# Nine feed-forward tiles as 18 small steps beside the graph units of a decoder layer

## The chip, the core and the metric

The kernel runs on one core of one Trainium2 chip. Its engines work side by side and wait for each other through semaphores: TensorE (PE, its weight loads PEld), VectorE (DVE), ScalarE (ACT), GpSimd (POOL) and SyncE (SP), which issues nearly all transfers. The metric is the device time of one execution in microseconds.

## The reference, cut to what matters

A decoder layer on 4 sequences of 256 tokens, 256 wide. Three parts, each added to its input and normed: causal attention (16 heads of 16), a two-layer graph attention over the 256 nodes of each sequence (8 heads of 32), and a mixture of experts. The last is the one whose work is moved:

```python
routing = softmax(x @ gate_w.T); rw, sel = top_k(routing, 4); rw = rw / rw.sum()
for each of 16 experts:      out += (silu(x @ gw.T) * (x @ uw.T)) @ dw.T * comb[:, e]     # 176 wide
shared = silu(x @ sgw.T) * (x @ suw.T) @ sdw.T                                            # 704 wide
x = layernorm(x + out + sigmoid(x @ shared_gate_w.T) * shared)
```

All is float32. Where that matters, an operand is split into a rounded part and its rest (`_hi`, `_lo`), and a product is three matmuls.

## The kernel before, in words

The program is written out by hand, engine by engine; each engine runs its instructions in order. A graph **unit** is one node tile of one pair of heads: 8 blocks (sequence and layer) of 8 units, 64 units in all. The main loop of every engine runs over **slots** 0 to 76; tables at the head of the file (`NORM_AT`, `SPLIT_AT`, `GATES_AT` and others) say in which slot a piece of attention, of the router or of the weight preparation stands beside the units.

In slot n, PE turns unit n-1's weights (`turn_alpha`, four transposes, L925), spreads node scores for two units (`spread`, L913) and every fourth slot weighs features (`weigh_features`, L941). VectorE adds the mask and takes minima for unit n+1 (`mask_and_min`, L1292) and copies the transposes of unit n-1 out of PSUM (`turned_alpha`, L1300). ScalarE does unit n's exponentials (L596) and unit n+2's leaky ramp (L587). Once per block come a division (`divide`, L1306 to L1311), the layer's end (`layer_out`, L1316 and, after layer 1, a residual and its moments), a turned copy (`turned_layer_out`, L1332 and L1333), and for the next block node scores (L878, back through L886 and L1284) and node features (L895, L899).

The feed-forward part treats the 16 experts and the shared one as 28 tiles of 128 hidden columns, and the 1024 tokens as two halves of 512. A **step** is one tile for one half: six gate and six up matmuls of 512 columns (`gate_up`, L1014), SiLU on ScalarE (`silu`, L626), on VectorE the product with up and that with the gates of the tokens (`hidden`, L1391, L1394), a rounding on ScalarE (`round_hidden`, L632), the rest on VectorE (L1398) and twelve down matmuls of 256 columns (`down`, L1032), which add up in PSUM over all tiles. Steps begin in slot 63 (`FFN_AT`) and go on after the last slot: the first half's tiles first, since its tokens are done first. A tile's weights are loaded (384 KB) and split by POOL (`split_gate_up` and `split_down`, L453 to L455) once per **load**: 46 loads for 56 steps, since ten loads serve both halves. Three slots hold split weights; the first three loads are split in slots 49, 53 and 57. The gates go to DRAM and come back as rows, broadcast over partitions (`load_gates`), in SP's queue with the weight loads.

The first half's gates are made in slots 40 to 48 (`center_logits`, `best_experts`, `share_gates`, L1342 to L1381), the second half's in slots 72 to 76.

```python
AHEAD = 18
FFN_AT = UNITS - 1
LOADS = [(j, (0,)) for j in range(AHEAD)]
for j in range(AHEAD, NF):
    LOADS += [(j, (0, 1))] + [(k, (1,)) for k in range(2 * (j - AHEAD) - 2, 2 * (j - AHEAD)) if k >= 0]
FFN = [(w, j, c) for w, (j, cs) in enumerate(LOADS) for c in cs]
```

Of the kernel before, what the change touches and what calls it, by code (L numbers as in the profile page):

```python
# [5 lines left out]
B, T, D = 4, 256, 256  # L6
P = 128
# [38 lines left out]
NORM_AT = {7: 1, 26: 2, 39: 3}  # L46
# [31 lines left out]
AHEAD = 18  # L78
FFN_AT = UNITS - 1
LOADS = [(j, (0,)) for j in range(AHEAD)]  # L80
for j in range(AHEAD, NF):
    LOADS += [(j, (0, 1))] + [(k, (1,)) for k in range(2 * (j - AHEAD) - 2, 2 * (j - AHEAD)) if k >= 0]
FFN = [(w, j, c) for w, (j, cs) in enumerate(LOADS) for c in cs]
LAST = {w: n for n, (w, j, c) in enumerate(FFN)}
# [5 lines left out]
def ffn_bank(n):  # L90

    return 6 if n >= 3 and n % 2 else 4


def bank_free(n):

    return n if n < 3 else 0 if n == 3 else n - 1

# [31 lines left out]
def decoder_layer(nc, xT, x, ctxT, wqkvT, bqkv, woT, bo, W0f, W0r, A0, b0, W1f, W1r, A1, b1,  # L130
# [8 lines left out]
    with ctx:  # L139
# [158 lines left out]
        def _(sp):  # L298
# [28 lines left out]
            def load_gates(n):  # L327

                w, j, c = FFN[n]
                if n >= GSL:  # L330
                    sp.wait_ge(S["c_used"], n - GSL + 1)
                cols = slice(c * CHUNK, (c + 1) * CHUNK)
                e, first = experts(j)
                done = S[f"cb_loaded{n % GSL}"]
                sp.dma_start(cb[0:first, n % GSL, :], gates[e:e + 1, cols].partition_broadcast(first)).then_inc(done, 16)
                if first < P:
                    sp.dma_start(cb[first:P, n % GSL, :],
                                 gates[e + 1:e + 2, cols].partition_broadcast(P - first)).then_inc(done, 16)
# [24 lines left out]
            store_gates(0)  # L363
            for w in range(WSL, 2 * WSL):
                load_hidden(w)
            sp.wait_ge(S["z_ready"], UNITS // 2)
            for n in range(GSL):
                load_gates(n)
            for n in range(GSL, len(FFN)):
                w = FFN[n - GSL][0]  # L370
                if n == AHEAD + 1:
                    store_gates(1)
# [9 lines left out]
        def _(pool):  # L382
# [108 lines left out]
            for n in range(SLOTS):  # L491
                if n > FFN_AT:
                    w = n - FFN_AT - 1 + WSL
# [19 lines left out]
                if n in SPLIT_AT:  # L513
                    pool.wait_ge(S["st_ready"], 8 * B)
                    pool.wait_ge(S["pv_done"], 4 * B)
                    pool.wait_ge(S["lr_done"], n)
# [3 lines left out]
            for w in range(SLOTS - FFN_AT - 1 + WSL, len(LOADS)):  # L520
# [10 lines left out]
        def _(act):  # L531
# [122 lines left out]
            for n in range(SLOTS):  # L654
# [47 lines left out]
        def _(pe):  # L702
# [293 lines left out]
            def gate_up(n):  # L996
                w, j, c = FFN[n]
                slot = w % WSL
                pe.wait_ge(S["w_split"], w + 1)
                if n == 0:  # L1000
                    pe.wait_ge(S["lr_done"], UNITS)
                    pe.wait_ge(S["aT_ready"], UNITS - 1)
                elif n == 3:
                    pe.wait_ge(S["aT_ready"], UNITS)
                    pe.wait_ge(S["gacc_copied"], len(BLOCKS))
                for which, used, ready in ((0, "silu_done", "g_ready"), (1, "u_used", "u_ready")):
                    bank = ffn_bank(n) + which
                    if bank_free(n):
                        pe.wait_ge(S[used], bank_free(n))
                    s = 0  # L1010
                    for k in range(KD):
                        cols = slice((2 * which + k) * P, (2 * which + k + 1) * P)
                        for lhs, a in ((whi[:, slot, cols], x2T_hi), (whi[:, slot, cols], x2T_lo), (wlo(slot, cols), x2T_hi)):
                            mm = pe.matmul(PS[:, bank, :], lhs, a[:, k, c * CHUNK:(c + 1) * CHUNK],  # L1014
                                           start=(s == 0), stop=(s == 3 * KD - 1))
# [3 lines left out]
            def down(n):  # L1019
                w, j, c = FFN[n]  # L1020
                slot, cols = w % WSL, slice(4 * P, WJ)
                first = n == 0 if c == 0 else n == AHEAD + 1
# [5 lines left out]
                for t in range(CHUNK // P):  # L1028
                    bank, out_cols = 2 * c + t // 2, slice((t % 2) * D, (t % 2 + 1) * D)
                    for s, (a, wd) in enumerate(((hid_hi, whi[:, slot, cols]), (hid_lo, whi[:, slot, cols]),  # L1030
                                                 (hid_hi, wlo(slot, cols)))):
                        mm = pe.matmul(PS[:, bank, out_cols], a[:, n % 2, t * P:(t + 1) * P], wd,  # L1032
# [52 lines left out]
            for n in range(SLOTS):  # L1085
# [63 lines left out]
                if n in TURN_GATES_AT:  # L1149
                    turn_gates(TURN_GATES_AT[n])  # L1150
                if n >= FFN_AT:
                    gate_up(n - FFN_AT)
# [481 lines left out]
```

## Time and profile before

| | us |
|---|---|
| three runs | 625.89, 630.61, 636.57 |
| their median | 630.61 |
| the profiled execution | 624.95 |
| its span in the trace | 623.2 |

| engine | busy us | share of the span |
|---|---|---|
| PE | 516.9 | 83% |
| VectorE | 384.5 | 62% |
| ScalarE | 253.7 | 41% |
| POOL | 248.7 | 40% |

The shares are means over stages that differ: attention and graph units of the first sequences (to about 300 us), the last graph units (to 365 us), the feed-forward tail. How full an engine was is read from a table of stretches, and what ends a wait from the instructions in order of time, where a bracket behind a row gives the idle time before it and the instruction that ended it.

### The profile page before, as it was taken

How to read it: one execution, taken by the hardware profiler on the slowest of the kernel's cores; microseconds unless marked ns; L12 is line 12 of the kernel's file. 1: busy time of each engine (PE TensorE's matmuls, PEld its weight loads, DVE VectorE, ACT ScalarE, POOL GpSimd, SP SyncE). 2: the span in 40 equal slices, each digit the busy share in tenths (PEclk: the TensorE clock that was granted, in tenths of full speed). 3: DMA queues.
4: the chain of work that ended last, by engine and by line, in shares of the span. 5: the costliest groups of instructions: out<-in, count | busy, mean ns of one | idle time of the engine just before them, and what ended most of it. 6: DMA issues, size and time to landing. Idle time of an engine off the chain costs nothing.

```text
span 623.2 us, 9127 instructions
## 1 busy us (share of the span) xinstructions
PE 516.9 (83%) x3148; PEld 400.7 (64%) x3148; DVE 384.5 (62%) x861; ACT 253.7 (41%) x612; POOL 248.7 (40%) x371
## 2 busy tenths in 40 slices
PE   5788569578769887687697689899999999999993
PEld 3556345456346565455465468787888888888882
DVE  2671733866476338555887767768875555555566
ACT  2235236282354444385854844242232322332230
POOL 4952012300052000040013026687966676666741
PEclk9899657787776676688756789899999999999998
DMA  8000000100000000002001222344454344334402
GB/s 216 16 20 3 17 2 1 34 1 2 3 0 2 0 18 1 4 1 76 2 6 48 54 58 84 127 135 139 136 161 137 114 139 141 120 129 144 154 25 67
DMA packets 20356, 39.50 MB, mean 63 GB/s; under 512 B 3428, under 2 KB 5670, under 8 KB 20312
## 3 DMA queue, kind: packets, MB, share of 16 engines
q1 hardware_dynamic: 19220, 37.19, 19.5%
q10 hardware_dynamic: 1092, 1.74, 0.9%
q8 instruction: 25, 0.41, 0.3%
q14 instruction: 19, 0.16, 0.1%
HBM read 37.67 MB, written 1.12 MB: 62 GB/s over the span
## 4 chain that ended last, share of the span: by engine, by line
PE 62%; DVE 19%; ACT 7%; issue 6%; DMA 3%; POOL 2%; SPq 1%; ACTq 0%; POOLq 0%; DVEq 0%
PE PS L1014 21%; PE PS L1032 10%; PE PS L925 4%; PE PS L941 4%; PE PS L895 3%; ACT al L596 2%; PE PS L760 2%; DVE negm L1214 2%; PE PS L834 2%; PE PS L899 2%; PE PS L860 2%; DVE al L1292 2%; DVE aT L1300 1%; PE PS L787 1%; PE PS L810 1%
## 5 line engine op out<-in xcount | busy, mean ns | idle before, releaser
L1014 PE MATMUL PS<-x2T_hi,q3T 128*128 128x512 f32 x284 | 106.2, 400 | 1.0 <-DVE aT L1300 1.0
L632 ACT ACTIVATE hid_hi<-qk 128x512 fp32r<-128x512 f32 x56 | 35.5, 633 | 141.9 <-DVE qk L1394 141.9
L1014 PE MATMUL PS<-x2T_lo,q3T 128*128 128x512 f32 x224 | 89.1, 398 | 0.0
L1398 DVE TENSOR_TENSOR hid_lo<-qk,hid_hi 128x512 fp32r<-128x512 f32 x56 | 59.4, 1061 | 43.0 <-ACT hid_hi L632 43.0
L925 PE MATMUL PS<-identf,al 128*128 128x128 f32 x256 | 54.3, 352 | 30.9 <-ACT al L596 29.5
L596 ACT ACTIVATE al<-al,gmin 128x256 f32<-128x256 f32 x128 | 63.5, 500 | 35.6 <-DVE gmin L1292 35.6
L441 POOL TENSOR_SCALAR_AFFINE_SELECT pT<-pT 128x512 f32<-128x512 f32 x32 | 22.2, 696 | 135.2 <-ACT pT L563 135.1
L1032 PE MATMUL PS<-q3T,hid_hi 128*128 128x256 f32 x284 | 70.2, 282 | 2.9 <-DVE hid_lo L1398 2.9
L455 POOL TENSOR_TENSOR k3T<-pT,q3T 128x512 fp32r<-128x512 f32 (+1 forms) x62 | 68.2, 1099 | 5.0
L1292 DVE CUSTOM_DVE_ANT_0 al<-al,mk 128x256 f32<-128x256 f32 x128 | 52.8, 450 | 24.7 <-ACT al L587 24.6
L925 PEld LDWEIGHTS PS<-identf,al 128*128 128x128 f32 x256 | 39.8, 182 | 42.5 <-ACT al L596 34.7
L1014 PE MATMUL PS<-x2T_hi,k3T 128*128 128x512 f32 x164 | 65.4, 399 | 0.0
L587 ACT ACTIVATE al<-PS,own 128x256 f32<-128x256 f32 x128 | 52.8, 465 | 27.7 <-PE PS L913 27.7
L1391 DVE TENSOR_TENSOR t<-PS,t 128x512 f32<-128x512 f32 x56 | 38.5, 688 | 41.3 <-PE PS L1014 41.2
L454 POOL CAST q3T<-pT 128x256 fp32r<-128x256 f32 (+1 forms) x92 | 48.2, 524 | 38.8 <-ACT al L587 38.8
L1032 PE MATMUL PS<-q3T,hid_lo 128*128 128x256 f32 x224 | 63.0, 281 | 0.0
L1014 PEld LDWEIGHTS PS<-x2T_hi,q3T 128*128 128x128 f32 x284 | 54.0, 190 | 12.0 <-issue 1.7
L453 POOL TENSOR_TENSOR idle_p<-mhalf 128x1 f32<-128x1 f32 x86 | 32.8, 381 | 71.0 <-PE PS L1032 43.5
L1300 DVE COPY aT<-PS 128x512 f32<-128x512 f32 x64 | 43.8, 685 | 20.1 <-PE PS L925 20.1
L1032 PEld LDWEIGHTS PS<-q3T,hid_hi 128*128 128x128 f32 x284 | 50.4, 189 | 6.0 <-DVE hid_lo L1398 3.6
L1014 PEld LDWEIGHTS PS<-x2T_lo,q3T 128*128 128x128 f32 x224 | 42.6, 190 | 7.7
L1394 DVE TENSOR_TENSOR qk<-onehot,t 128x512 f32<-128x512 f32 x56 | 45.5, 813 | 1.9
(217 smaller groups left out, 1014.3 us busy)
## 6 DMA issues: line engine op xcount, KB each, us to landing
pT<-in_ffnW SPq DMA_DIRECT2D x46, 384.0 KB, 3.1
onehot<-gates SPq DMA_DIRECT2D x28, 256.0 KB, 3.9
onehot<-gates SPq DMA_DIRECT2D x8, 224.0 KB, 3.3
onehot<-gates SPq DMA_DIRECT2D x8, 192.0 KB, 3.3
onehot<-gates SPq DMA_DIRECT2D x8, 160.0 KB, 3.4
xT_sb<-in_xT SPq DMA_DIRECT2D x4, 256.0 KB, 2.9
xres<-in_x SPq DMA_DIRECT2D x4, 256.0 KB, 2.7
onehot<-gates SPq DMA_DIRECT2D x8, 128.0 KB, 3.4
```

Source lines behind the costliest of these rows:

```text
L454: chain.link(pool.tensor_copy(whi[:, slot, cols], wraw[:, slot, cols]))
L455: pool.tensor_tensor(wlo(slot, cols), wraw[:, slot, cols], whi[:, slot, cols].bitcast(f32), ALU.subtract).then_inc(S[done], 1)
L587: ins = act.activation(al[:, n % ALS, r, :], PS[:, 4, r * T:(r + 1) * T], ACT.Prelu, scale=0.2, alpha=5.0, bias=own[:, g % 2, c:c + 1])
L596: ins = act.activation(a, a, ACT.Exp, scale=-1.0, bias=gmin[:, g % 2, t * GH + h:t * GH + h + 1], accum_out=gsum[:, g % 2, t, h:h + 1])
L925: mm = pe.transpose(PS[:, 5 + n % 2, a * P:(a + 1) * P], al[:, n % ALS, a // 2, m * P:(m + 1) * P], identf[:])
L1014: mm = pe.matmul(PS[:, bank, :], lhs, a[:, k, c * CHUNK:(c + 1) * CHUNK], start=(s == 0), stop=(s == 3 * KD - 1))
L1032: mm = pe.matmul(PS[:, bank, out_cols], a[:, n % 2, t * P:(t + 1) * P], wd, start=(first and s == 0 and t % 2 == 0), stop=(last and s == 2 ...
L1292: ins = dve.tensor_tensor_reduce(out=a, in0=a, in1=mk[:, g % 2, t, :], scale=1.0, scalar=3.4e38, op0=ALU.add, op1=ALU.min, accum_out=gmin[ ...
L1300: dve.tensor_copy(aT[:, n % ATS, :, :], PS[:, 5 + n % 2, :].rearrange("p (a c) -> p a c", c=P)).then_inc(S["aT_ready"], 1)
L1391: dve.tensor_tensor(hu[:, buf, :], PS[:, ffn_bank(n) + 1, :], sg[:, buf, :], ALU.mult).then_inc(S["u_used"], 1)
L1394: dve.tensor_tensor(hid[:, buf, :], cb[:, n % GSL, :], hu[:, buf, :], ALU.mult).then_inc(S["c_used"], 1)
L1398: dve.tensor_tensor(hid_lo[:, buf, :], hid[:, buf, :], hid_hi[:, buf, :].bitcast(f32), ALU.subtract).then_inc(S["hid_ready"], 1)
```

## The change

Nine tiles of the first half are done as 18 small steps of 256 tokens in slots 44 to 61; the other 47 steps keep their form and begin in slot 63 as before. A small step has six gate and six up matmuls of 256 columns into the two halves of one PSUM bank (2), so the next small step's gate and up wait for `u_used` of the one before. Its SiLU is computed as half the gate times (1 + tanh of half the gate): tanh on ScalarE, two products on VectorE in place of one. Gate and up of step m stand in PE's slot 44 + m, its down matmuls (six) in slot 47 + m. Nine loads serve these steps, and the other steps need 45, of which two serve both halves: 54 loads for 46. Their first three splits move to slots 40, 41 and 43, and the first half's gates to slots 39 to 43. The mask of sequence 2 moves from slot 26 to 27.

```diff
-NORM_AT = {7: 1, 26: 2, 39: 3}
+NORM_AT = {7: 1, 27: 2, 39: 3}
-SPLIT_AT = {49: 0, 53: 1, 57: 2}
-TURN_LOGITS_AT = {40: 0, 72: 1}
-CENTER_AT = {41: 0, 72: 1}
-GATE_EXP_AT = {41: 0, 73: 1}
-BEST_AT = {45: 0, 73: 1}
-GATES_AT = {46: 0, 74: 1}
-TURN_GATES_AT = {48: 0, 76: 1}
+SPLIT_AT = {40: 0, 41: 1, 43: 2}
+TURN_LOGITS_AT = {39: 0, 72: 1}
+CENTER_AT = {40: 0, 72: 1}
+GATE_EXP_AT = {40: 0, 73: 1}
+BEST_AT = {41: 0, 73: 1}
+GATES_AT = {42: 0, 74: 1}
+TURN_GATES_AT = {43: 0, 76: 1}
...
+EARLY, AHEAD = 9, NF - 2
+SMALL = 2 * EARLY
+FFN_AT, SMALL_AT = UNITS - 1, 44
+LOADS = [(j, (0,)) for j in range(AHEAD)] + [(AHEAD, (0, 1))] + [(j, (1,)) for j in range(AHEAD - 2)]
+LOADS += [(NF - 1, (0, 1)), (AHEAD - 2, (1,)), (AHEAD - 1, (1,))]
+FFN = [(w, LOADS[w][0], 0, g) for w in range(EARLY) for g in range(2)]
+FFN += [(w, j, c, None) for w, (j, cs) in enumerate(LOADS) if w >= EARLY for c in cs]
...
+SHIFT = FFN_AT - SMALL
...
+def bank_free(n):
+
+    return n if n < SMALL + 3 else 0 if n == SMALL + 3 else n - 1
...
             def silu(n):
...
+                if n < SMALL:
+                    act.activation(sg[:, n % 2, at], PS[:, 2, 0:T], ACT.Tanh, scale=0.5).then_inc(S["silu_done"], 1)
...
             def gate_up(n):
...
+                    target = PS[:, 2, which * T:(which + 1) * T] if n < SMALL else PS[:, ffn_bank(n) + which, :]
                     if bank_free(n):
-                        pe.wait_ge(S[used], bank_free(n))
+                        pe.wait_ge(S["u_used" if n < SMALL else used], bank_free(n))
...
+                if SMALL_AT <= n < SMALL_AT + SMALL:
+                    gate_up(n - SMALL_AT)
                 if n >= FFN_AT:
-                    gate_up(n - FFN_AT)
-                if n > FFN_AT + 1:
-                    down(n - FFN_AT - 2)
+                    gate_up(n - SHIFT)
+                if n >= SMALL_AT + 3:
+                    down(n - SMALL_AT - 3)
...
+            def gated(n):
...
+                dve.wait_ge(S["silu_done"], n + 1)
+                if n < SMALL:
+                    chain.link(dve.scalar_tensor_tensor(hu[:, buf, at], sg[:, buf, at], 1.0, PS[:, 2, T:2 * T],
+                                                        ALU.add, ALU.mult))
+                    dve.scalar_tensor_tensor(hu[:, buf, at], PS[:, 2, 0:T], 0.5, hu[:, buf, at],
+                                             ALU.mult, ALU.mult).then_inc(S["u_used"], 1)
...
+                dve.wait_ge(S[f"cb_loaded{n % GSL}"], 16 * gate_loads(n))
+                dve.tensor_tensor(hid[:, buf, at], gate_rows(n), hu[:, buf, at], ALU.mult).then_inc(S["c_used"], 1)
...
+            def rest(n):
...
+                dve.wait_ge(S["hid_rounded"], n + 1)
+                dve.tensor_tensor(hid_lo[:, buf, at], hid[:, buf, at], hid_hi[:, buf, at].bitcast(f32),
+                                  ALU.subtract).then_inc(S["hid_ready"], 1)
...
+                if SMALL_AT + 2 <= n < SMALL_AT + 2 + SMALL:
+                    rest(n - SMALL_AT - 2)
+                if SMALL_AT < n <= SMALL_AT + SMALL:
+                    gated(n - SMALL_AT - 1)
```

On PE before, from the transposes of unit 55 to those of unit 57 and the weighted features behind them (L925 the transposes, L913 the spread, L941 the features):

```order
L925 MATMUL PS<-identf,al 128x128 [waits aT_ready,alpha_ready]
L925 MATMUL PS<-identf,al 128x128 x3
L913 MATMUL PS<-nsT,onehot 128x256 [waits lr_done]
L913 MATMUL PS<-nsT,onehot 128x256
L925 MATMUL PS<-identf,al 128x128 [waits aT_ready,alpha_ready]
L925 MATMUL PS<-identf,al 128x128 x3
L941 MATMUL PS<-aT,feat 32x256 [waits aT_ready]
L941 MATMUL PS<-aT,feat 32x256 x7
```

On PE now, the piece between the transposes of two neighbouring units there (L1051 gate and up of a small step, here its up half; L1071 the down matmuls of the step three before; L958 the next unit's transposes):

```order
L1051 MATMUL PS<-x2T_hi,q3T 128x256 [waits u_used]
L1051 MATMUL PS<-x2T_lo,q3T 128x256
L1051 MATMUL PS<-x2T_hi,q3T 128x256 x2
L1051 MATMUL PS<-x2T_lo,q3T 128x256
L1051 MATMUL PS<-x2T_hi,q3T 128x256
L1071 MATMUL PS<-q3T,hid_hi 128x256 [waits wd_split,hid_ready]
L1071 MATMUL PS<-q3T,hid_lo 128x256
L1071 MATMUL PS<-k3T,hid_hi 128x256
L1071 MATMUL PS<-q3T,hid_hi 128x256
L1071 MATMUL PS<-q3T,hid_lo 128x256
L1071 MATMUL PS<-k3T,hid_hi 128x256
L958 MATMUL PS<-identf,al 128x128 [waits aT_ready,alpha_ready]
```

A unit's transposes, which stood behind the last unit's spread or features, now stand behind twelve gate and up matmuls and six down matmuls. On VectorE before, one unit there (L1292 mask and minimum, whose second row reads its accumulator; L1300 the copy of the transposes):

```order
L1292 ISA al,gmin<-al,mk 128x256 [waits lr_done]
L1292 ISA gmin 128x1
L1292 ISA al,gmin<-al,mk 128x256
L1292 ISA gmin 128x1
L1300 COPY aT<-PS 128x512 [waits gpv_done,aT_ps]
```

And now, one unit (L1333 and L1341 are the former L1292 and L1300; L1450 the rest of an older step, L1433 and L1435 the two products, L1442 that with the gates):

```order
L1333 ISA al,gmin<-al,mk 128x256 [waits lr_done]
L1333 ISA gmin 128x1
L1333 ISA al,gmin<-al,mk 128x256
L1333 ISA gmin 128x1
L1341 COPY aT<-PS 128x512 [waits gpv_done,aT_ps]
L1450 TENSOR_TENSOR hid_lo<-qk,hid_hi 128x256 [waits hid_rounded,down_done]
L1433 SCALAR_TENSOR_TENSOR t<-t,PS 128x256 [waits silu_done]
L1435 SCALAR_TENSOR_TENSOR t<-PS,t 128x256 [waits dve_step]
L1442 TENSOR_TENSOR qk<-wqkv_sb,t 128x256 [waits cb_loaded3,u_used]
```

The copy of a unit's transposes now stands ahead of the products that release `u_used`, in the same unit.

## Rows read from the trace of the kernel before

**Rows 1.** The page, chain that ended last: share of the span by line.

```profile
PE PS L1014 21%; PE PS L1032 10%; PE PS L925 4%; PE PS L941 4%; PE PS L895 3%; ACT al L596 2%; PE PS L760 2%; DVE negm L1214 2%; PE PS L834 2%; PE PS L899 2%; PE PS L860 2%; DVE al L1292 2%; DVE aT L1300 1%; PE PS L787 1%; PE PS L810 1%
```

**Rows 2.** Stretches: us; PE, PEld, DVE, ACT, POOL busy; clock, DMA share, GB/s.

```profile
296.00:307.60 11.60, 7.35 (x45) 5.26 (x46) 10.26 (x36) 9.90 (x34) 0.00 (x0) 0.74 0.01 2
307.60:365.10 57.50, 45.50 (x260) 32.38 (x258) 44.60 (x143) 36.56 (x119) 10.21 (x13) 0.67 0.14 40
365.10:405.00 39.90, 36.87 (x206) 30.71 (x207) 28.09 (x38) 14.18 (x22) 25.81 (x39) 0.96 0.28 90
433.00:607.00 174.00, 174.00 (x990) 151.77 (x989) 106.55 (x129) 50.73 (x84) 119.63 (x184) 1.00 0.41 127
```

**Rows 3.** PE in order of time, one step of the tail: start, duration, instruction.

```profile
470.06 0.40 PE L1014 MATMUL PS<-x2T_hi,q3T 128*128 128x512 f32 x1
...
472.85 0.28 PE L1032 MATMUL PS<-q3T,hid_hi 128*128 128x256 f32 x1
...
474.28 0.40 PE L1014 MATMUL PS<-x2T_hi,q3T 128*128 128x512 f32 x1
```

**Rows 4.** PE in order of time, graph units of slots 45 to 59.

```profile
308.56 1.07 PE L941 MATMUL PS<-aT,feat 128*32 128x256 f32 x16
309.56 0.28 PE L878 MATMUL PS<-w1h,ghT_hi 128*128 128x16 f32 x1
...
313.16 0.41 PE L895 MATMUL PS<-w1h,ghT_hi 128*128 128x256 f32 x1
...
314.61 0.41 PE L895 MATMUL PS<-w1l,ghT_hi 128*128 128x256 f32 x1
...
315.46 0.41 PE L895 MATMUL PS<-w1h,ghT_hi 128*128 128x256 f32 x1
...
317.76 1.05 PE L925 MATMUL PS<-identf,al 128*128 128x128 f32 x4
...
351.33 0.66 PE L925 MATMUL PS<-identf,al 128*128 128x128 f32 x4 [0.32 <-ACT al L596]
```

**Rows 5.** VectorE in order of time, graph units of slots 42 to 61.

```profile
302.27 0.24 DVE L1306 RECIPROCAL grec<-gsum 128x16 f32<-128x16 f32 x1
...
303.61 0.42 DVE L1292 CUSTOM_DVE_ANT_0 al<-al,mk 128x256 f32<-128x256 f32 x1
...
304.30 0.69 DVE L1300 COPY aT<-PS 128x512 f32<-128x512 f32 x1
304.90 0.68 DVE L1316 SCALAR_TENSOR_TENSOR gy<-gneg,gy 128x512 f32<-128x512 f32 x1
...
312.38 0.20 DVE L1351 TENSOR_REDUCE r_s<-o_sb 128x4 f32<-128x64 f32 x1
...
328.14 1.48 DVE L1292 CUSTOM_DVE_ANT_0 al<-al,mk 128x256 f32<-128x256 f32 x1
...
353.50 0.68 DVE L1316 SCALAR_TENSOR_TENSOR gy<-gneg,gy 128x512 f32<-128x512 f32 x1
...
356.09 0.42 DVE L1292 CUSTOM_DVE_ANT_0 al<-al,mk 128x256 f32<-128x256 f32 x1
...
359.04 0.69 DVE L1332 CAST x2T_hi<-PS 128x512 fp32r<-128x512 f32 x1 [0.61 <-PE PS L965]
...
360.37 0.41 DVE L1292 CUSTOM_DVE_ANT_0 al<-al,mk 128x256 f32<-128x256 f32 x1
```

**Rows 6.** Stretches in which VectorE makes the first half's gates.

```profile
312.38:313.92 1.54, 1.54 (x8) 1.19 (x6) 1.37 (x11) 0.52 (x2) 0.00 (x0) 0.50 0.00 0
315.22:319.46 4.24, 3.60 (x15) 2.74 (x13) 3.90 (x14) 1.46 (x5) 2.34 (x3) 0.50 0.00 0
```

**Rows 7.** POOL in order of time: a split beside the units, one in the tail.

```profile
328.02 1.32 POOL L455 TENSOR_TENSOR k3T<-pT,q3T 128x512 fp32r<-128x512 f32 x1
...
417.65 0.19 POOL L453 TENSOR_TENSOR idle_p<-mhalf 128x1 f32<-128x1 f32 x1 [0.35 <-PE PS L1032]
```

**Rows 8.** VectorE in order of time: the norm ahead of sequence 2's mask.

```profile
227.97 0.74 DVE L1258 TENSOR_SCALAR x<-resid,meanvar,rstd 128x256 f32<-128x256 f32 x2 [0.83 <-POOL rstd L446]
```

More of the change, by code:

```diff
@@ L72, in project_bank, with step_columns, buffer_free @@
     return piece if i == 0 else (6, 7, 6)[piece] if i == 1 else 3
[L78 to L84, printed above, removed]
+EARLY, AHEAD = 9, NF - 2
[5 more added lines that the diff above has]
+FFN += [(w, j, c, None) for w, (j, cs) in enumerate(LOADS) if w >= EARLY for c in cs]
+LAST = {step[0]: n for n, step in enumerate(FFN)}
+SECOND = min(n for n, step in enumerate(FFN) if step[2] == 1)
+SHIFT = FFN_AT - SMALL
 WSL, GSL = 3, 4
 OUT_STEP = max(n for n, step in enumerate(FFN) if step[2] == 0) + 2
[L90 to L97, printed above, removed]
+def step_columns(n):
+    g = FFN[n][3]
+    if g is None:
+        return slice(0, CHUNK), slice(0, CHUNK)
+    return slice(g * T, (g + 1) * T), slice(n // 2 % 2 * T, (n // 2 % 2 + 1) * T)
+def buffer_free(n):
+    return n - 3 if n < SMALL else n - 1
 def experts(j):
@@ L363, in _ @@
             store_gates(0)
+            for n in range(GSL):
+                load_gates(n)
             for w in range(WSL, 2 * WSL):
                 load_hidden(w)
-            sp.wait_ge(S["z_ready"], UNITS // 2)
-            for n in range(GSL):
-                load_gates(n)
             for n in range(GSL, len(FFN)):
                 w = FFN[n - GSL][0]
-                if n == AHEAD + 1:
+                if n == SECOND:
                     store_gates(1)
@@ L515, in _ @@
                     pool.wait_ge(S["pv_done"], 4 * B)
-                    pool.wait_ge(S["lr_done"], n)
+                    pool.wait_ge(S["z_ready"], n // 2)
                     split_gate_up(SPLIT_AT[n])
                     split_down(SPLIT_AT[n])
-            for w in range(SLOTS - FFN_AT - 1 + WSL, len(LOADS)):
+            for w in range(SLOTS - FFN_AT - 1 + EARLY + WSL, len(LOADS)):
                 split_gate_up(w)
@@ L996, in gate_up @@
             def gate_up(n):
-                w, j, c = FFN[n]
+                w, j, c, g = FFN[n]
                 slot = w % WSL
@@ L1013, in gate_up @@
                         for lhs, a in ((whi[:, slot, cols], x2T_hi), (whi[:, slot, cols], x2T_lo), (wlo(slot, cols), x2T_hi)):
-                            mm = pe.matmul(PS[:, bank, :], lhs, a[:, k, c * CHUNK:(c + 1) * CHUNK],
-                                           start=(s == 0), stop=(s == 3 * KD - 1))
+                            mm = pe.matmul(target, lhs, a[:, k, tokens], start=(s == 0 and (which == 0 or n >= SMALL)),
+                                           stop=(s == 3 * KD - 1), skip_group_check=True)
                             s += 1
@@ L1027, in down @@
                     pe.wait_ge(S["combT_ready"], c + 1)
-                for t in range(CHUNK // P):
+                here, at = step_columns(n)
+                for t in range(here.start // P, here.stop // P):
                     bank, out_cols = 2 * c + t // 2, slice((t % 2) * D, (t % 2 + 1) * D)
+                    rows = slice(at.start + t * P - here.start, at.start + (t + 1) * P - here.start)
                     for s, (a, wd) in enumerate(((hid_hi, whi[:, slot, cols]), (hid_lo, whi[:, slot, cols]),
                                                  (hid_hi, wlo(slot, cols)))):
-                        mm = pe.matmul(PS[:, bank, out_cols], a[:, n % 2, t * P:(t + 1) * P], wd,
+                        mm = pe.matmul(PS[:, bank, out_cols], a[:, n % 2, rows], wd,
                                        start=(first and s == 0 and t % 2 == 0), stop=(last and s == 2),
@@ L1516, in _ @@
                     turned_gates(TURN_GATES_AT[n])
-            for n in range(SLOTS - FFN_AT - 1, len(FFN)):
+            for n in range(SLOTS - SHIFT - 1, len(FFN)):
                 hidden(n)
```

87 lines of the change are left out of this document (51 added, 36 removed).

## The prediction

> **What bounds the kernel now.** I read three views, in this order. The chain of waits says which lines set the end: the feed-forward matmuls of lines 1014 and 1032 lead it with 21% and 10% [rows 1]. The table by stretches says where each engine is full [rows 2]. From 433 to 607 us PE is busy 174.00 of 174.00 us at a granted clock of 1.00: the tail is PE's, and a 512-token step is one period of 4.22 us, from 470.06 to 474.28, of which the twelve 256-column down matmuls take 1.43 us, 0.119 each [rows 3]. From 307.60 to 365.10 us run graph units 44 to 63: VectorE 44.60, PE 45.50 of 57.50 us, clock 0.67, so neither is full. I then read that stretch instruction by instruction for what a unit passes between engines [rows 4, 5].
>
> **What goes.** Nine steps leave the tail: 9 x 4.22 = 38.0 us [rows 3]. The head of the tail, with the last graph block in it, and its end keep their order, so I take no more off. Eight more weight loads come in (54 for 46), and most tail steps now have a load each. POOL's two splits of a load fit into a step: at one load a step it still waited 0.35 us for PE [rows 7]. That prices the loads at 0; at worst the 0.35 us are lost on each of the 24 steps between the two double loads, 8 us. I take 1.
>
> **What comes: a loop of two engines.** Eighteen small steps stand in the units. In a unit PE now issues twelve gate and up matmuls, six down matmuls of an older step, and then the next unit's four transposes. VectorE copies those transposes out, does the older step's rest, and then the two products that free the one PSUM bank. Gate and up of the next step wait for the second product. So everything named runs one after the other, once per unit; only the mask-and-minimum, the gate product, ScalarE and the spread lie beside it. Prices at 2.4 GHz: 18 matmuls at 0.119 are 1.43 + 0.71 us [rows 3], the transposes 0.66 [rows 4], the copy 0.60 (304.30 to 304.90), the rest 0.34 and two products 0.42 each. The trace has none of these three; their nearest row is the 128x256 mask-and-minimum, 0.42 us long and 0.34 from one start to the next [rows 5]. Sum: 4.58 us. At 1.2 GHz a 256-column matmul starts every 0.212 us (314.61 to 315.46, four of them) and the transposes take 1.05 [rows 4]: 2.55 + 1.28 + 1.05 + 1.78 = 6.66 us. Hand-overs are left out. Eighteen loops, the first three without down matmuls and the first without a rest, take 80.0 us at 2.4 and 115.7 at 1.2.
>
> **The graph's own work in those units** adds to the loop where it lies in it. Twice, weighted features (1.00, 308.56 to 309.56) and node scores until they are back on PE (2.82, 309.56 to 312.38) take the place of the 0.60 copy: 2 x 3.2 [rows 4, 5]. Twice, node features, 4.60 at 1.2 GHz (313.16 to 317.76) and half of that at 2.4, outlast VectorE's 1.78: 1.0 in all at 2.4, 5.6 at 1.2 [rows 4]. On VectorE stand two divisions of 1.34 (302.27 to 303.61), layer ends of 0.68 and 2.59 (353.50 to 356.09) and two turned copies of 1.33 (359.04 to 360.37) [rows 5]. That is 16.1 us at 2.4; at 1.2, with weighted features twice as long, 22.7.
>
> **POOL beside it.** Nine loads are split in these units now, three before. A mask-and-minimum that began during POOL's 1.32 us subtraction took 1.48 us instead of 0.42 [rows 5, 7]. Six more loads with two subtractions each cost 0 if all of them meet VectorE waiting, and 12 x 1.06 = 12.7 us if each holds a step of the loop. VectorE waits for over a third of a loop, so I take 2. By the Trainium skill, SBUF — State Buffer, "Who interferes with whom", a VectorE instruction with two SBUF inputs and a GpSimd one that reads SBUF exclude each other for the whole instruction, casts too; by it the upper end would be the nearer, and the forecast 661.
>
> **Sum.** The stretch: 80.0 + 16.1 + 2 = 98.1 us at 2.4 for 57.5 now, +40.6; at 1.2 140.4, +82.9. The first half's gates move ahead of it: 1.54 + 4.24 us [rows 6], put where VectorE was busy 10.26 of 11.60 us [rows 2]. At most 1.3 hide there: +4.5; nothing or 5.8 are the ends. Batch 2's mask a slot later saves the 0.8 us that VectorE waited for POOL's rstd [rows 8]; if the wait only moves, 0. The earlier splits (slots 40 to 43) I cost at 0, since POOL had nothing to do there [rows 2]; held up, they would delay the first small step, once. The transfers too: the first gate rows are fetched while unit 44 runs; later ones (eighteen fetches of half rows for nine whole ones) and the weight loads stand alternately in SP's queue, where a load that waits for POOL's down split holds back the gate rows of a step two or three units later, so it costs something only from there on, and the DMA engines were 14% busy [rows 2]. Tanh and rounding run on ScalarE while PE is in its down matmuls and transposes; late, they would hold the two products. Together: 40.6 + 4.5 - 0.8 - 38.0 + 1 = +7.3 us with all loops at 2.4, +49.6 with all at 1.2.
>
> **The clock chooses between them.** It was 0.67 in these units with PE busy 79% of the time, and 0.96 in the 40 us after it with 92% [rows 2]. In the new loop PE has work for 2.8 of 4.58 us at 2.4 and 4.9 of 6.66 at 1.2, in denser groups than now but with a gap of 1.8 us in every unit, and longer ones at divisions and layer ends, so nearer to the first. I take a clock of 0.75 to 0.8, half the time or three loops in five at 2.4: 7.3 + 0.4 x 42.3 = +24 us. On the profiled execution's 624.95 us that gives **650** (rounded up for the hand-overs). The shown runs have their median 5.7 us above that execution; I don't add it, since they spread over more.
>
> **Rivals.**
> - *All loops at 2.4* (0.20): 624.95 + 7.3 = 632 us, no change. For it: the clock stays at 1.00 through the tail, and eighteen matmuls a unit fill much of PE's idle time; against it: PE still idles nearly two fifths of each loop. The Trainium skill, TensorE: Matmul & The Clock Gate, "What's actually happening", says that throttled is the default and activity releases it; by that rule the added matmuls would lift the clock of the whole stretch, and the trace's 0.96 with PE at 92% speaks for it, its 0.67 at 79% against.
> - *All at 1.2* (0.12): 675 us. For it the 0.67; against it that groups of 4.9 us are as dense as the tail's.
> - *VectorE is the bound and the steps hide in PE's idle time* (0.08), the faster side. VectorE's work in a unit is 0.69 + 0.60 + 0.34 + 3 x 0.42 = 2.89 us [rows 5]; 18 of them, VectorE's 8.6 us of graph work and 2 for POOL make 62.6 us: +5.1 + 4.5 - 0.8 - 38.0 + 1 = -28, or 597 us. It needs the next unit's transposes not to queue behind the step, and they do; for it speaks only that ScalarE and VectorE run units ahead at places. It decides where a loop falls below 4.2 us (no change) or 3.5 (2% faster).
> - *The tail doesn't shrink by all nine steps* (0.06): with a load a step POOL or the transfers set the pace and 0.35 us are lost on all 41 steps that bring one; +14 us, 664. Against it stands POOL's wait [rows 7].
>
> **Chances and range.** The forecast has 0.54, with 638 to 668 as its own range. A measurement of this kernel tells about 2%, 12.6 us, from no change, so slower begins at 643. Slower: 0.50 of the forecast's 0.54, with 0.12 and 0.06: 0.68. Within 2%: 0.18 of the first rival and 0.04 of the forecast: 0.22. Faster: 0.08 and 0.02 of the first rival: 0.10. Low and high, 630 and 672, take in the forecast, most of the first rival and the last one.
>
> **What would show it.** Right: after a unit's step, transposes that start straight behind the down matmuls; VectorE's copy ended by the transposes in each unit, with over 1.5 us of idle before it; gate matmuls whose idle time is ended by line 1435's product; about 18 x 5.4 us and 115 to 120 us from the first small step to the first large one; tail steps still 4.22 us. Wrong: a loop under 4.2 us, a granted clock near 1.0 or 0.6 in the units, tail steps over 4.3 us, or a first small step that waits for gate rows.

## The result and the profile after

The change makes the kernel slower: 662.29 us median (655.55 to 663.44, 4 runs) against 630.43 of the kernel before in the same session, a ratio of 1.0508, 95% interval 1.0405 to 1.0612. The profiled execution of the changed kernel took 662.75 us; its span is 661.01 us, 37.8 over the profiled one of before. The loss lies mainly in one stretch, which grew by 57.0 us while the tail gave back 35.9. The places are the end of the first spread, the starts of the transposes of units 36 and 43 and of the first 512-token step, and the end of the last gate matmul:

| part of the span, us | before | after | difference |
|---|---|---|---|
| start to the first spread's end | 52.02 | 58.49 | +6.5 |
| to unit 36 | 230.40 | 231.64 | +1.2 |
| units 36 to 43 (first half's gates) | 22.98 | 30.69 | +7.7 |
| unit 43 to the first 512-token step | 59.68 | 116.70 | +57.0 |
| 512-token steps (56, now 47) | 241.59 | 205.74 | -35.9 |
| the rest | 16.54 | 17.74 | +1.2 |

The table by stretches of the changed kernel answers to [rows 2]; its columns are the same. The second row is the stretch of the small steps, the third the tail.

```profile
290.00:320.60 30.60, 18.17 (x121) 12.30 (x120) 23.39 (x74) 15.15 (x50) 10.90 (x14) 0.72 0.11 40
320.80:437.50 116.70, 80.96 (x578) 72.36 (x576) 69.61 (x201) 50.76 (x157) 29.40 (x52) 0.86 0.20 60
437.50:661.00 223.50, 209.48 (x1182) 181.16 (x1182) 151.49 (x211) 64.80 (x108) 172.33 (x258) 0.97 0.41 131
```

In the small steps PE is busy 69% of the time and VectorE 60%: two engines that both wait, at a granted clock of 0.86 where it was 0.67 before. The costliest groups on the page say for whom (out, in, count, busy us, mean ns, idle before and what ended it). Two groups of the changed kernel, and the copy of the transposes in the kernel before:

```profile
L1051 PE MATMUL PS<-x2T_hi,q3T 128*128 128x512 f32 (+1 forms) x348 | 122.1, 385 | 34.7 <-DVE t L1435 32.1
L1341 DVE COPY aT<-PS 128x512 f32<-128x512 f32 x64 | 43.9, 686 | 54.2 <-PE PS L958 54.2
...
L1300 DVE COPY aT<-PS 128x512 f32<-128x512 f32 x64 | 43.8, 685 | 20.1 <-PE PS L925 20.1
```

Gate matmuls waited 32.1 us for the second product of line 1435, and VectorE's copy of the transposes waited 54.2 us for PE, which was 20.1 before. One unit shows both ends of it. PE in order of time, from the gate matmuls of one small step to those of the next:

```profile
391.12 0.35 PE L1051 MATMUL PS<-x2T_hi,q3T 128*128 128x256 f32 x1 [2.19 <-DVE t L1435]
...
392.61 0.28 PE L1071 MATMUL PS<-q3T,hid_hi 128*128 128x256 f32 x1
...
393.33 0.60 PE L958 MATMUL PS<-identf,al 128*128 128x128 f32 x4
...
396.24 0.36 PE L1051 MATMUL PS<-x2T_hi,q3T 128*128 128x256 f32 x1 [2.07 <-DVE t L1435]
```

VectorE in the same unit:

```profile
393.96 0.69 DVE L1341 COPY aT<-PS 128x512 f32<-128x512 f32 x1 [1.84 <-PE PS L958]
394.57 0.73 DVE L1450 TENSOR_TENSOR hid_lo<-qk,hid_hi 128x256 fp32r<-128x256 f32 x1
395.22 0.41 DVE L1433 SCALAR_TENSOR_TENSOR t<-t,PS 128x256 f32<-128x256 f32 x1
395.67 0.42 DVE L1435 SCALAR_TENSOR_TENSOR t<-PS,t 128x256 f32<-128x256 f32 x1
396.12 0.43 DVE L1442 TENSOR_TENSOR qk<-wqkv_sb,t 128x256 f32<-128x256 f32 x1
```

Read the two together: PE stands still for the 2.07 us before 396.24, VectorE for the 1.84 us before its copy. One loop is 391.12 to 396.24, 5.12 us, at a granted clock of 1.00: gate and up 1.49, down 0.72, transposes 0.63, copy 0.61, rest 0.65, products and hand-over 1.02. The rest takes 0.65 from start to start here since POOL subtracts beside it:

```profile
393.75 1.27 POOL L478 TENSOR_TENSOR q3T<-pT,q3T 128x512 fp32r<-128x512 f32 x1
```

The tail answers to [rows 3]: a step is 4.22 us as it was, 523.53 to 527.75.

```profile
523.53 0.40 PE L1051 MATMUL PS<-x2T_hi,q3T 128*128 128x512 f32 x1
...
527.75 0.40 PE L1051 MATMUL PS<-x2T_hi,q3T 128*128 128x512 f32 x1
```

### The profile page after: what moved, and what is told of

Same layout as the page of the kernel before. It is cut to its first block, busy times and chain, and to the rows that moved or that the text cites. A ratio compares the mean times of both kernels' runs of the same rounds, so it can differ in the third digit from the quotient of the medians.

```text
span 661.0 us, 9525 instructions
## 1 busy us (share of the span) xinstructions
PE 529.1 (80%) x3256; PEld 418.5 (63%) x3256; DVE 398.6 (60%) x906; ACT 256.7 (39%) x630; POOL 280.3 (42%) x419
## 4 chain that ended last, share of the span: by engine, by line
PE 60%; DVE 22%; issue 8%; ACT 4%; DMA 2%; POOL 2%; SPq 1%; ACTq 0%; POOLq 0%; DVEq 0%
PE PS L1051 23%; PE PS L1071 10%; PE PS L958 3%; PE PS L928 3%; PE PS L793 2%; PE PS L867 2%; PE PS L974 2%; DVE aT L1341 2%; DVE al L1333 2%; DVE negm L1255 2%; DVE hid_lo L1450 2%; PE PS L843 2%; PE PS L932 1%; PE PS L820 1%; DMA bo_sb<-in_bo 1%
## 5 line engine op out<-in xcount | busy, mean ns | idle before, releaser
L1051 PE MATMUL PS<-x2T_hi,q3T 128*128 128x512 f32 (+1 forms) x348 | 122.1, 385 | 34.7 <-DVE t L1435 32.1
L661 ACT ACTIVATE hid_hi<-qk 128x512 fp32r<-128x512 f32 (+1 forms) x65 | 37.2, 573 | 161.6 <-DVE qk L1442 161.6
L1051 PEld LDWEIGHTS PS<-x2T_hi,q3T 128*128 128x128 f32 x348 | 68.6, 201 | 48.5 <-issue 39.0
L1051 PE MATMUL PS<-x2T_lo,q3T 128*128 128x512 f32 (+1 forms) x260 | 98.7, 380 | 0.0
L476 POOL TENSOR_TENSOR idle_p<-mhalf 128x1 f32<-128x1 f32 x102 | 43.9, 430 | 115.1 <-PE PS L1071 54.0
L1450 DVE TENSOR_TENSOR hid_lo<-qk,hid_hi 128x512 fp32r<-128x512 f32 (+1 forms) x65 | 57.9, 891 | 37.5 <-ACT hid_hi L661 37.5
L478 POOL TENSOR_TENSOR k3T<-pT,q3T 128x512 fp32r<-128x512 f32 (+1 forms) x72 | 77.0, 1070 | 5.8
L1071 PE MATMUL PS<-q3T,hid_hi 128*128 128x256 f32 x300 | 75.4, 291 | 2.0 <-DVE hid_lo L1450 2.0
L619 ACT ACTIVATE al<-al,gmin 128x256 f32<-128x256 f32 x128 | 63.5, 500 | 34.7 <-DVE gmin L1333 34.7
L1341 DVE COPY aT<-PS 128x512 f32<-128x512 f32 x64 | 43.9, 686 | 54.2 <-PE PS L958 54.2
L958 PE MATMUL PS<-identf,al 128*128 128x128 f32 x256 | 51.2, 336 | 23.6 <-ACT al L619 22.3
L1333 DVE CUSTOM_DVE_ANT_0 al<-al,mk 128x256 f32<-128x256 f32 x128 | 53.8, 457 | 21.7 <-ACT al L610 21.5
L1051 PE MATMUL PS<-x2T_hi,k3T 128*128 128x512 f32 (+1 forms) x172 | 66.2, 385 | 0.0
L1071 PE MATMUL PS<-q3T,hid_lo 128*128 128x256 f32 x224 | 64.9, 290 | 0.0
L1071 PEld LDWEIGHTS PS<-q3T,hid_hi 128*128 128x128 f32 x300 | 55.4, 198 | 4.7 <-DVE hid_lo L1450 2.6
L958 PEld LDWEIGHTS PS<-identf,al 128*128 128x128 f32 x256 | 38.4, 175 | 30.9 <-ACT al L619 25.7
L1051 PEld LDWEIGHTS PS<-x2T_lo,q3T 128*128 128x128 f32 x260 | 53.1, 204 | 6.6
L477 POOL CAST q3T<-pT 128x256 fp32r<-128x256 f32 (+1 forms) x108 | 56.7, 525 | 0.0
L1442 DVE TENSOR_TENSOR qk<-onehot,t 128x512 f32<-128x512 f32 x47 | 45.5, 968 | 1.6
```

What stands on the lines that cost most here:

```text
L476: pool.tensor_tensor(idle_p[:], mhalf[:, 0:1], mhalf[:, 0:1], ALU.mult)
L477: chain.link(pool.tensor_copy(whi[:, slot, cols], wraw[:, slot, cols]))
L478: pool.tensor_tensor(wlo(slot, cols), wraw[:, slot, cols], whi[:, slot, cols].bitcast(f32), ALU.subtract).then_inc(S[done], 1)
L619: ins = act.activation(a, a, ACT.Exp, scale=-1.0, bias=gmin[:, g % 2, t * GH + h:t * GH + h + 1], accum_out=gsum[:, g % 2, t, h:h + 1])
L958: mm = pe.transpose(PS[:, 5 + n % 2, a * P:(a + 1) * P], al[:, n % ALS, a // 2, m * P:(m + 1) * P], identf[:])
L1051: mm = pe.matmul(target, lhs, a[:, k, tokens], start=(s == 0 and (which == 0 or n >= SMALL)), stop=(s == 3 * KD - 1), skip_group_check=True)
```

## The experiments

The theory: the order of two in-order queues, TensorE's and VectorE's, makes the loop, and the loop makes the stretch long. A stretch that is given below by its length alone runs from the first small step to the first 512-token step: 114.7 us in the change. Rivals: VectorE has too much work, the one PSUM bank with its long wait is enough, or PE's clock.

**VectorE's order alone.** Rest and products go ahead of the copy of the transposes:

```diff
+                if SMALL_AT + 2 <= n < SMALL_AT + 2 + SMALL:
+                    rest(n - SMALL_AT - 2)
+                if SMALL_AT < n <= SMALL_AT + SMALL:
+                    gated(n - SMALL_AT - 1)
                 if 0 < n <= UNITS:
                     turned_alpha(n - 1)
...
                     center_logits(CENTER_AT[n])
-                if SMALL_AT + 2 <= n < SMALL_AT + 2 + SMALL:
-                    rest(n - SMALL_AT - 2)
-                if SMALL_AT < n <= SMALL_AT + SMALL:
-                    gated(n - SMALL_AT - 1)
```

> Only VectorE's order changes: the rest and the products of a small step stand ahead of the copy of the unit's transposes. Theory: the down matmuls and transposes (1.37 us at 2.4 GHz) run on PE while ScalarE and VectorE do tanh and products, the loop is again about 2.9 us and VectorE's sum the bound: 75-85 us for the stretch, 622-634 in all. Rival 1 (amount of PE work and clock): 654-668. Rival 2 (the one PSUM bank): 654-668.

Measured: 630.62 us (625.3 to 636.8, 10 runs), ratio to the kernel before 1.0009, interval 0.9972 to 1.0046. The same instructions with four lines moved are 32 us shorter than the change. The stretch is 87.5 us, where 75 to 85 was expected. VectorE in two units of it:

```profile
365.44 0.42 DVE L1433 SCALAR_TENSOR_TENSOR t<-t,PS 128x256 f32<-128x256 f32 x1 [0.41 <-ACT t L652]
365.89 0.42 DVE L1435 SCALAR_TENSOR_TENSOR t<-PS,t 128x256 f32<-128x256 f32 x1
366.35 0.43 DVE L1442 TENSOR_TENSOR qk<-wqkv_sb,t 128x256 f32<-128x256 f32 x1
366.69 0.68 DVE L1341 COPY aT<-PS 128x512 f32<-128x512 f32 x1
...
368.57 0.42 DVE L1433 SCALAR_TENSOR_TENSOR t<-t,PS 128x256 f32<-128x256 f32 x1 [0.17 <-ACT t L652]
```

The loop is 3.13 us (365.44 to 368.57), the copy waits for nothing, and what ends VectorE's short waits is ScalarE's tanh. Two such units by stretches:

```profile
364.30:370.60 6.30, 5.87 (x48) 5.49 (x48) 5.28 (x14) 4.80 (x16) 3.53 (x6) 1.00 0.30 90
```

PE is busy 5.87 of 6.30 us: the loop of two engines is gone, and in the plain units PE is nearly full. One bank and all of VectorE's work allow 3.13 us, and both this unit and the one of 5.12 us above ran at a granted clock of 1.00, so none of the three rivals makes the loop. From unit 43 to the first 512-token step PE is not the one full engine:

```profile
313.00:402.50 89.50, 72.98 (x577) 65.77 (x577) 77.48 (x201) 51.87 (x160) 31.09 (x52) 0.93 0.26 78
```

VectorE is busy 77.48 us of it and PE 72.98, and PE's waits end on VectorE: 7.6 us ahead of gate matmuls, 6.2 at the ends of blocks. Part of the gain can be the clock's: 12.2 us of these 89.5 ran at 1.2 GHz, 31.8 of 116.7 in the change. How much of the 32 us that is was not separated.

**TensorE's order alone.** Each step's matmuls go behind the next unit's transposes and spread:

```diff
                 if n + 2 < UNITS and n % 2 == 0:
                     spread(n // 2 + 1)
+                if SMALL_AT < n <= SMALL_AT + SMALL:
+                    gate_up(n - SMALL_AT - 1)
+                if SMALL_AT + 4 <= n <= SMALL_AT + SMALL:
+                    down(n - SMALL_AT - 4)
...
-                if SMALL_AT <= n < SMALL_AT + SMALL:
-                    gate_up(n - SMALL_AT)
                 if n >= FFN_AT:
                     gate_up(n - SHIFT)
-                if n >= SMALL_AT + 3:
+                if n >= SMALL_AT + SMALL:
                     down(n - SMALL_AT - 3)
```

> Only PE's order changes: a small step's gate, up and down matmuls stand behind the next unit's transposes and spread instead of ahead of them. Theory (the loop gate/up - down - transposes - copy - rest - products costs the units their time): the transposes and the copy leave the loop, which becomes gate/up 1.43 + tanh about 0.5 + two products 0.9 = 2.9 us at 2.4 GHz, about VectorE's own 2.9. The stretch from the first small step to the first large one falls from 115 us to 75-83, the time from 662 to 622-632. Rival 1 (the units pay for the amount of added PE work at a low clock, in whatever order): within 8 us of the change, 654-668. Rival 2 (the one PSUM bank, gate/up waiting for the products, is the whole loss): as rival 1, since that wait stays.

Measured: 640.62 us (635.72 to 646.79, 4 runs), ratio 1.0115 (1.0039 to 1.0192). That is 21.7 us under the change, where 30 to 40 were expected; the profiled execution is the longest of the four, and its stretch is 96.7 us. Its units show why: ScalarE, in order of time:

```profile
385.24 0.41 ACT L661 ACTIVATE hid_hi<-qk 128x256 fp32r<-128x256 f32 x1
387.37 0.38 ACT L652 ACTIVATE t<-PS 128x256 f32<-128x256 f32 x1 [1.71 <-PE PS L1051]
387.65 0.50 ACT L619 ACTIVATE al<-al,gmin 128x256 f32<-128x256 f32 x1
```

and PE's next transposes:

```profile
388.78 0.66 PE L958 MATMUL PS<-identf,al 128*128 128x128 f32 x4 [0.75 <-ACT al L619]
```

The tanh of a step stands ahead of the next unit's exponentials. It waits 1.71 us for gate and up, the exponentials wait behind it, and the transposes for them: a third queue, 3.5 to 4.1 us from transposes to transposes at the full clock. I had not followed ScalarE's.

**ScalarE's order as well.** In three kernels the tanh (and the rounding) went behind the next unit's exponentials:

```diff
                 if n < UNITS:
                     exps(n)
+                if SMALL_AT + 2 <= n < SMALL_AT + 2 + SMALL:
+                    round_hidden(n - SMALL_AT - 2)
+                if SMALL_AT < n <= SMALL_AT + SMALL:
+                    silu(n - SMALL_AT - 1)
...
-                if SMALL_AT < n <= SMALL_AT + SMALL:
-                    round_hidden(n - SMALL_AT - 1)
-                if SMALL_AT <= n < SMALL_AT + SMALL:
-                    silu(n - SMALL_AT)
```

With TensorE's order:

> The TensorE-first version (transposes ahead of gate/up and down) with ScalarE's exponentials ahead of the tanh. In the version without ScalarE's change the loop went transposes 0.41, gate and up 1.4 to 1.6, wait and tanh 0.4, exponentials 1.0, next transposes: 3.7 to 4.1 us at 2.4 GHz. Theory A (that loop through ScalarE held it): the exponentials come right behind their mask, and a unit costs VectorE's 3.1 us or TensorE's 2.9 to 3.2: stretch 78 to 84 instead of 96.7, time 620 to 628 instead of 640.6. Rival B (the products behind VectorE's copy hold it, as the change's own order does): 635 to 642.

Measured: 631.66 us, but from 621.76 to 639.65 in four runs, without a ratio; stretch 88.4. The same kernel again, in more runs:

> The version with the transposes ahead on TensorE and the exponentials ahead on ScalarE once more, in more rounds, since its four runs lay between 621.8 and 639.7 us and left no ratio. Theory A (the granted clock of an execution sets where in that span a run lies: 621.8 at a mean of 0.870, 639.7 at 0.836): again two groups, the mean clock of the shorter runs over 0.86, a median of 625 to 638. Rival (the long runs were disturbed ones): nearly all between 620 and 627, and a ratio under 0.995.

Measured: 638.29 us (631.88 to 643.29, 6 runs), ratio 1.0114 (1.0055 to 1.0173). The rival fell, and theory A missed too: five of the six lay together, the median is just over its 638, and the shortest run had a mean clock of 0.853, not over 0.86. Only its order holds: the longest run had 0.826. The ten runs of the two kernels, which are one program, have a median of 638.15 us, so rival B of the first expectation (635 to 642, the products behind VectorE's copy) came out rather than A: in the first of the two traces PE still waits 12.4 us for the second product, with TensorE's order alone 10.0. The stretch from unit 43 to the first large step, in the first of the two:

```profile
313.00:403.80 90.80, 74.49 (x579) 66.12 (x577) 72.98 (x201) 50.66 (x160) 29.70 (x52) 0.93 0.25 77
```

and in the second:

```profile
319.60:416.60 97.00, 80.03 (x578) 71.08 (x577) 72.93 (x201) 50.62 (x160) 29.91 (x52) 0.87 0.24 72
```

VectorE does 72.98 and 72.93 us in both; PE's time grows from 74.49 to 80.03 with the lower clock. The loop through ScalarE was real but small: at the full clock plain units take 3.06 to 4.03 us from gate matmuls to gate matmuls in both traces, and 3.44 to 4.19 in the version with TensorE's order alone, some 2 us for all of them. The rest of the shorter stretch goes with the clock that an execution gets, and between the medians, 640.62 and 638.15, the runs overlap.

With VectorE's order:

> The VectorE-first version with ScalarE's order changed as well: a small step's tanh now stands behind the next unit's exponentials instead of ahead of them (and the rounding with it). What was seen in the version with VectorE's order alone: the exponentials began 0.28 us after the tanh in every unit, and the tanh waited 1.4 to 2.2 us for gate and up, so the transposes of a unit still waited for the step before. Theory A (the waits go round through ScalarE too): without that the loop is gate/up 1.43 + tanh 0.3 + products 0.9, under what VectorE does in a unit (0.84 + 0.60 + 0.33 + 0.90 + 0.42 = 3.1 us), so the stretch from slot 43 to the first large step falls from 87.5 to 78 to 83 us and the time from 630.6 to 621 to 627. Rival B (VectorE is already the bound with its products ahead, ScalarE's place is slack): 628 to 633.

Measured: 635.28 us (627.67 to 639.68, 10 runs), ratio 1.0046 (1.0001 to 1.0091), stretch 90.1. A's gain did not come; the time is even 2.3 us over B's range. In the plain units PE was at 5.87 of 6.30 us already, and at the ends of blocks it waits for VectorE, so a shorter path through ScalarE had little to give. B named VectorE as the bound: it is the fuller engine over the stretch (77.48 us to 72.98 with VectorE's order alone), though not in the plain units.

With all three:

> All three orders at once: transposes ahead of gate/up and down on TensorE, rest and products ahead of the copy of the transposes on VectorE, exponentials ahead of the tanh on ScalarE. If queue order alone made the change slow, a unit now costs VectorE's own work, 3.1 us, and the graph's own work some 14 to 16 us in the stretch: 18 x 3.2 + 15 = 73 us, against 59.7 of the kernel before and 36 less in the tail: 612 to 620. Rival (the clock: a fuller stretch is granted less than the 0.86 to 0.93 seen so far, and TensorE at 1.2 GHz needs 5.5 us per unit): 622 to 632, with a granted clock under 0.75 in the stretch.

Measured: 639.45 us (637.42 to 643.03, 4 runs), ratio 1.0166 (1.0108 to 1.0224), stretch 95.3, clock 0.84: my expectation missed by 20 us. Plain units at the full clock take 3.06 to 4.04 us, no better than the 3.06 to 3.74 with VectorE's order alone, and VectorE meets POOL:

```profile
386.41 1.29 DVE L1444 TENSOR_TENSOR qk<-wqkv_sb,t 128x256 f32<-128x256 f32 x1
...
386.14 1.28 POOL L478 TENSOR_TENSOR q3T<-pT,q3T 128x512 fp32r<-128x512 f32 x1
```

The gate product took 1.29 us instead of 0.43. Twelve of the eighteen were held so, 7.3 us in all; with VectorE's order alone it was ten, 6.8 us, so POOL does not tell the two kernels apart. The clock does: 30.9 us of the stretch from unit 43 on ran at 1.2 GHz here, 12.2 there, and of the 17.7 us between the two profiled executions 8.6 lie in that stretch and 8.7 ahead of unit 36, where both run the same instructions. So the lower clock speaks for the rival, though it stayed above the 0.75 that the rival named. How much of the 20 us is POOL's was not separated. The 15 us for the graph's own work were too few as well: with VectorE's order alone the stretch is 87.5 us for eighteen plain units of 3.1 to 3.7.

**The gates' early slots alone.** The kernel before with the change's slots for the first half's gates and splits, without small steps:

```diff
-SPLIT_AT = {49: 0, 53: 1, 57: 2}
...
-GATES_AT = {46: 0, 74: 1}
-TURN_GATES_AT = {48: 0, 76: 1}
+SPLIT_AT = {40: 0, 41: 1, 43: 2}
...
+GATES_AT = {42: 0, 74: 1}
+TURN_GATES_AT = {43: 0, 76: 1}
...
```

> The kernel before with the first half's gates in slots 39 to 43 and the first three weight splits in slots 40, 41 and 43, without small steps. Theory: this part of the change costs 4.5 us (0 to 7) ahead of unit 44, of which some comes back later, where the gates stood beside node features: 630-637. Rival (the moved gates and splits are a good part of the loss): 640 or more.

Measured: 635.05 us (627.93 to 642.0, 10 runs), ratio 1.006 (1.0009 to 1.0111). Units 36 to 43 take 29.61 us, +6.6, and from unit 43 to the first 512-token step it takes 56.31, -3.4: half of the price comes back in the slots that no longer hold the gates.

**Fewer tiles, the change's order.** Five tiles early, beside units 52 to 61:

```diff
-EARLY, AHEAD = 9, NF - 2
+EARLY, AHEAD = 5, NF - 2
...
-FFN_AT, SMALL_AT = UNITS - 1, 44
+FFN_AT, SMALL_AT = UNITS - 1, 52
```

> Five tiles instead of nine as small steps, in slots 52 to 61; gates and splits as in the change. Theory (each unit with a step pays, each tile gives back 4.22 us): ten loops instead of eighteen; the units from slot 52 on cost about 32 us more than before, the earlier gates 5, the tail gives back 21: 644-650. Rival (a fixed cost of having small steps at all, such as gates, splits and transfers): 654 or more. If the loss were in the tail (a load per step), it would stay too: 655-663.

Measured: 650.06 us (649.77 to 652.9, 4 runs), ratio 1.0301 (1.0253 to 1.0349). Unit 43 to the first large step is 91.4 us, 31.8 over the kernel before for ten small steps: 3.2 us each, as in the change (57.0 for eighteen, 3.2). The cost goes by steps; in both, the gates' 3.4 us are gone from that part.

**Fewer tiles, VectorE's order, late gates.** The same two numbers in the kernel with VectorE's order alone, and the first half's gates where they were before the change:

```diff
-SPLIT_AT = {40: 0, 41: 1, 43: 2}
...
-GATES_AT = {42: 0, 74: 1}
-TURN_GATES_AT = {43: 0, 76: 1}
+SPLIT_AT = {47: 0, 49: 1, 51: 2}
...
+GATES_AT = {46: 0, 74: 1}
+TURN_GATES_AT = {48: 0, 76: 1}
```

> Five tiles early (ten small steps beside units 52 to 61) with rest and products ahead of VectorE's copy, and the first half's gates in the slots that they had before the change (41 to 48). Theory A (a small step in this order costs the units 30/18 = 1.7 us, a tile moved gives the tail 4.2 back, and the gates' early place and the slower first 60 us cost some 4 and 6 us whatever the number of tiles): 5 x (4.2 - 3.4) = 4 us gained, the gates' 4 not paid: 624 to 632, under 1% from the kernel before. Rival B (the first steps of the row cost most and the five tiles are not paid back): 634 to 645.

Measured: 629.41 us (624.17 to 637.22, 12 runs), ratio 0.9981 (0.9948 to 1.0015). Ten small steps cost 16.7 us (76.4 for 59.7), 1.7 each; the tail gives 241.59 - 221.08 = 20.5, or 4.1 a tile. A tile is two small steps, so it gains 4.1 - 3.4 = 0.7 us in VectorE's order, and loses 2 x 3.2 - 4.0 = 2.4 in the change's order. No version here beat the kernel before by more than its interval.

**The mask in its old slot.** One line of the change:

```diff
-NORM_AT = {7: 1, 27: 2, 39: 3}
+NORM_AT = {7: 1, 26: 2, 39: 3}
```

> The change with batch 2's mask back in its old slot. Theory: its move is worth nothing or up to 0.8 us either way, so the time is that of the change (655 to 664), and the spreads of slots 26 to 30 come at the same distances within 1 us. It is also a second look at the first 60 us of the program, whose code the change leaves alone but whose first spread came 6.5 us later in the changed kernel's trace: if that is the clock of the execution, it can fall either way; if something in the changed program brings it, it is about 58 us again.

Measured: 661.67 us in one run. From the spread for unit 24 to that for unit 34 it takes 58.93 us, the change 59.28 and the kernel before 58.92. The later slot costs 0.35 us; six of the other eight kernels with it take 59.23 to 59.32 there, two 56.5. The first spread ends at 57.42 us, so the early loss stayed without the mask's move.

## Why the prediction was right, and where its sizes were off

The direction and the mechanism were right: 650 forecast, 662.29 measured, within the range. Against the profiled execution of before the forecast was +24 us, the trace has +37.8.

- **The loop of two engines** is shown. Transposes start straight behind the down matmuls, the copy waits for them in every unit with a step (1.61 to 4.07 us from the third on), the gate matmuls wait for line 1435, and undoing VectorE's half alone takes 32 us off. First small to first large step: 114.7 us, where 115 to 120 was said.
- **Its size and the clock were both misjudged and cancelled, which is luck.** At 2.4 GHz the two plain loops from 386.19 on take 4.93 and 5.12 us, not 4.58. Of that 0.2 to 0.3 is POOL's, on the rest, which the sum had priced apart; in twelve of sixteen loops the rest took the 0.33 to 0.34 that it was priced at. What the sum lacked in every loop is 0.17 of hand-over behind the products (1.01 for 0.84) and up to 0.07 on gate and up: eighteen times 0.2 are some +4 us. The clock was 0.86, not 0.75 to 0.8: 31.8 of 116.7 us at 1.2 GHz. If those loops took 6.66/4.58 as long, they were 22 us of work at 2.4, and four loops in five ran there instead of three: 0.2 x 42.3 = -8. The other 4 or so that make the stretch come out must lie in the graph's own work; no run separates them. The rule that stood beside the first rival (the Trainium skill, TensorE: Matmul & The Clock Gate, "What's actually happening", that activity releases the clock) is borne out in part: more matmuls, 578 in 116.7 us for 260 in 57.5, came with 0.86 for 0.67, but PE's busy share fell from 79% to 69%. The rival's 1.00 did not come.
- **POOL beside it:** the price of 2 us held. The eighteen rests average 0.49 us instead of 0.41, 1.4 in all; two gate products, which lie beside the loop, took 0.60 and 0.64 instead of 0.43. The rule of the Trainium skill that I set against it (SBUF — State Buffer, "Who interferes with whom") has a two-input VectorE operation and a GpSimd one exclude each other for the whole instruction. The trace agrees: the rest at 394.57 began with 0.45 us of POOL's 1.27 still to come and took 0.32 longer, and in this trace and the two with VectorE's products ahead that are quoted above, a rest or gate product that began inside a subtraction was longer by what was left of that subtraction, less some 0.13 us. The upper end did not come because only five of the eighteen rests met one. With VectorE ahead it is the gate product that meets them, 1.29 us for 0.43.
- **The gates ahead** were 4.5 and measured 6.6 alone, 7.7 in the change: the end of my range (5.8) was too near. The ten kernels with the gates there take 28.95 us (8.5 of them at 1.2 GHz) to 30.70 (17.0) for units 36 to 43, against 22.98 (5.9). So 6.0 is the price at the better clock, nothing of the 1.3 us hid, and the 7.7 came with three times as much time at 1.2 GHz as before.
- **The mask** was to save 0.8 and costs 0.35: the wait for rstd is gone and no spread comes sooner. The other 0.9 us ahead of unit 36 say nothing of the change: that part takes 225.8 to 236.2 us in the ten kernels with small steps, which run the same instructions there but for the mask.
- **The tail** gave 35.9 for nine steps, and 1.2 was lost at the end: 34.7, where I had 37. Its steady steps stayed at 4.22. At the end the last down matmuls ran at 1.2 GHz (0.41 us each, 0.28 at the full clock); seven of the other kernels with small steps take 16.5 us there, as before.
- **The first 60 us** were not in the sum at all: +6.5, told below.

The missing 13.6 us are these: 6.5 at the start, 3.2 at the gates, 1.2 + 0.8 ahead of them (the mask in it), 2.3 in the tail, less 0.5 in the stretch. Of the rivals, "VectorE is the bound and the steps hide" said what it needs, that the transposes don't queue behind the step. With that undone the loop came to 3.13 us, and its 597 still did not come: VectorE was then busy 77.48 us from unit 43 on, where the rival had 62.6 from unit 44, PE was nearly full in the plain units, and the first 60 us and the gates took their part.

## What to carry to other kernels

When work is put into another engine's idle time, follow every in-order queue for one round: here TensorE's and VectorE's order closed a loop together, ScalarE's a smaller one, and moving four lines was worth 32 us. Then set the price per step against what it gives back elsewhere: 3.2 us a step against 2.0 returned is a loss at any number of steps, and 1.7 is nearly nothing. Idle time at a low clock is not free room: with the loop gone, PE and VectorE were both near full (72.98 and 77.48 of 89.50 us), and a further reordering gave nothing that the runs can tell.

## What the runs showed of the hardware

The first 28 us of the program run the same instructions in all kernels, and at 28.69 us TensorE is at the same matmul in the kernel before and in the one with all three orders. There one kept a granted clock of 1.00 (2.4 GHz) and the other fell to 0.50 (1.2 GHz). The stretch from 21.8 to 52 us, first in the kernel before:

```profile
21.80:52.00 30.20, 25.85 (x230) 17.09 (x229) 18.47 (x42) 9.94 (x16) 19.45 (x26) 1.00 0.04 11
```

in the kernel with early gates and no small steps:

```profile
21.80:52.00 30.20, 25.85 (x230) 17.09 (x229) 18.46 (x42) 9.96 (x16) 19.43 (x26) 1.00 0.05 11
```

and in the change:

```profile
21.80:52.00 30.20, 26.89 (x199) 18.11 (x197) 17.61 (x41) 9.42 (x14) 18.12 (x24) 0.78 0.04 11
```

The profiles of all nine other kernels with small steps begin like the last: their first spread ends at 56.4 to 59.0 us, against 52.0 in the two without. It is not the chip alone: the kernel with early gates and three of those with small steps ran on the same one. With one profile of each kernel it is not shown to follow from the small steps, and what would carry it to the start of the program stays open.
